# Decoder layer on eight cores: paired mixing slots, padded products, per-head 64-row products in the recurrence, a longer filler

## The edit

- The slots are reordered to (w, r), (k, g), (v), and two slots share one tanh, one coefficient tile of 64 rows and one wait. Instead of two products for a group of slots there are five for each slot (10, 10 and 5), each 32 rows of output; their tanh is one instruction for a pair. The products with Bp and with tdB run over 128 rows, the added ones zero; that with tdA has 128 output columns, the added ones those of tdB, whose result meets zero rows.
- The coefficients of the fifth slot (v) move behind the products of r and k, its mixing behind level 1.
- The receptance is held once, 128 x 256 without zeros; each level multiplies each head alone, from 64 rows, into banks that stand side by side.
- The diagonal is computed as whole 128x128 score products per head and tile from u*r and the unscaled k, and copied under the identity mask straight from PSUM.
- The gate's first product is split into one with x and one with the mixed part.
- ident is made on GpSimd, shift on VectorE, so each of the 128 rows of "early" has 170 elements of 4 bytes instead of 558; "turn" is issued by ScalarE. The running decay products are all made ahead of the keys.
- The first filler is 4 products, the wait for "turn", and 9 more, instead of 10 and the wait.

```diff
-ORDER = (0, 3, 1, 2, 4)
-W_, R_, K_, V_, G_ = range(NS)
...
-EARLY, NEARLY = _offsets((("ident", P), ("shift", NS * SRC), ("A", NS * LR), ("cols", 10)))
...
+EARLY, NEARLY = _offsets((("A", NS * LR), ("cols", 10)))
...
+        def diagonal():
+            return ps[:, 4 * 512:6 * 512].rearrange("p (n z) -> p n z", n=NH)[:, :, 0:S].rearrange("p n (k t) -> p n k t", k=NK)
...
-            pool.dma_start(turn[:], turn_d).then_inc(d_turn, 16)
+            g.memset(ident[:], 1.0).then_inc(eye_done, 1)
+            pool.wait_ge(eye_done, 1)
+            g.affine_select(ident[:], ident[:], [[-1, P]], ALU.is_equal, 0.0, base=0, channel_multiplier=1).then_inc(eye_done, 1)
...
+            for j in range(LEVELS - 2):
+                if j > 0:
+                    pool.wait_ge(tot_up, j)
+                tv = tot[j][:].rearrange("p (n two) -> p n two", two=2)
+                g.tensor_tensor(tot[j + 1][:], tv[:, :, 0], tv[:, :, 1], ALU.mult).then_inc(tot_up, 1)
...
+            act.dma_start(turn[:], turn_d).then_inc(d_turn, 16)
...
-            def tanh_of(q):
-                s0, s1 = PROJECTED[q]
-                n = (s1 - s0) * SRC
-                act.wait_ge(h_pe, q + 1)
-                for i in range(NS):
-                    src = bank[HB[q]][i * LR:(i + 1) * LR, 0:n] if i < P // LR else bank[HB[q]][0:LR, S:S + n]
-                    last = a.activation(hT[:, s0:s1, :].rearrange("m s (t i) -> m (s t) i", i=NS)[:, :, i], src, ACT.Tanh)
-                last.then_inc(h_done, 1)
-            tanh_of(0)
-            tanh_of(1)
-            tanh_of(2)
+            def coefficients_tanh(k):
+                n = LR * len(SLOTS[k])
+                act.wait_ge(h_pe, k + 1)
+                a.activation(hT[0:n, k, :].rearrange("m (t i) -> m t i", i=NS),
+                             bank[HB[k]][0:n, 0:NS * SRC].rearrange("m (i t) -> m t i", i=NS), ACT.Tanh).then_inc(h_done, 1)
+            coefficients_tanh(0)
+            coefficients_tanh(1)
             act.wait_ge(w1_pe, 1)
-            a.activation(w1[:], bank[3][0:TDR, 0:S], ACT.Tanh).then_inc(w1_done, 1)
+            a.activation(w1[:], bank[2][:, 0:S], ACT.Tanh).then_inc(w1_done, 1)
+            act.wait_ge(w2_pe, 1)
+            a.activation(dec[:], bank[2][:, S:2 * S], ACT.Exp, bias=col["td_miu"]).then_inc(dec_done, 1)
+            act.wait_ge(r_pe, 1)
+            a.activation(rp[:], bank[4][:, 0:S], ACT.Copy).then_inc(r_done, 1)
+            act.wait_ge(k_done, 1)
+            a.activation(kq0[:], kq[:], ACT.Copy).then_inc(kq0_done, 1)
+            a.activation(ur[:], bank[4][:, 0:S], ACT.Copy, scale=col["u"]).then_inc(ur_done, 1)
+            coefficients_tanh(2)
...
+            v.memset(bp[HR:P], 0.0).then_inc(pad_done, 1)
+            v.memset(hT[HR:P], 0.0).then_inc(pad_done, 1)
+            v.memset(hT[LR:HR, MT - 1], 0.0).then_inc(pad_done, 1)
+            dve.wait_ge(d_turn, 16)
+            dve.wait_ge(eye_done, 2)
+            for k in range(MT):
+                n = len(SLOTS[k])
+                eye = lambda o: ident[:, o:o + n * ROWS].rearrange("p (s q) -> p s q", s=n)[:, :, 0:SRC]
+                v.scalar_tensor_tensor(shift[:, SLOTS[k][0] * SRC:(SLOTS[k][-1] + 1) * SRC].rearrange("p (s q) -> p s q", s=n),
+                                       eye(0), turn[:, 1 + k:2 + k].bitcast(F32), eye(1), ALU.mult, ALU.subtract).then_inc(shift_done, 1)
...
+            def slot_input(p):
                 mix_in(p)
                 dve.wait_ge(mixed_done, p + 1)
                 v.tensor_tensor(x5[:, p], mixed[:, p], xT[:, 1:], ALU.add).then_inc(x5_dve, 1)
-            mix_in(G_)
...
-                    rv = rp[:, k].rearrange("p n (b two h) -> p n b two h", two=2, h=h)[:, :, :, 1, :]
-                    later = total(j, k)[:, :, 0].unsqueeze(1).unsqueeze(3).to_broadcast([P, NH, HD // h, h])
+                    rv = odd(rp[:, tile(k)], h)
+                    later = bc(total(j, k)[:, :, 0], [P, HD // h, h])
...
-                    dve.wait_ge(ds_done, 1)
+                    dve.wait_ge(ds_pe, 1)
                     dve.wait_ge(at_dve, MASKED)
-                    v.copy_predicated(at[:].rearrange("p k n t -> p (k n) t"),
-                                      ident.bitcast(I32).unsqueeze(1).to_broadcast([P, NK * NH, P]),
-                                      bc(dsum[:].rearrange("p k n -> p (k n)"), [P, NK * NH, P])).then_inc(at_dve, 1)
+                    v.copy_predicated(at[:], ident[:].bitcast(I32).unsqueeze(1).unsqueeze(1).to_broadcast([P, NH, NK, P]),
+                                      diagonal()).then_inc(at_dve, 1)
             v.tensor_scalar(mask[:], mask_i, 0.0, None, ALU.not_equal).then_inc(mask_done, 1)
...
-            warm(10, 7)
+            warm(4, 7)
             pe.wait_ge(d_turn, 16)
             turn0 = pe.value_load(turn[0:1, 0:1], min_val=0, max_val=NS - 1)
             turns = [(turn0 + s * (B * S % NS)) % NS for s in ORDER]
-            pe.wait_ge(d_early, 16)
+            warm(9, 7)
+            pe.wait_ge(eye_done, 2)
             for k, slots in enumerate(SLOTS):
                 pe.wait_ge(ln_xn, k + 1)
-                t.transpose(bank[k][:, 0:P], xn[:, LN_MIX + k, :], ident)
+                t.transpose(bank[k][:, 0:P], xn[:, LN_MIX + k, :], ident[:]).then_inc(mixT_pe, 1)
+                pe.wait_ge(shift_done, k + 1)
                 c = slice(slots[0] * SRC, (slots[-1] + 1) * SRC)
-                t.matmul(bank[3 + k][:, 0:len(slots) * SRC], xn[:, LN_MIX + k, :], shift[:, c], start=True, stop=True).then_inc(mix_pe, 1)
-            def coefficients(q):
-                s0, s1 = PROJECTED[q]
-                pe.wait_ge(xx_done, s1 // 2 + 1)
-                n = (s1 - s0) * SRC
-                b = bank[HB[q]]
-                t.matmul(b[:, 0:n], A[:, 0:P], xx[:, s0 * SRC:s1 * SRC], start=True, stop=True)
-                t.matmul(b[0:LR, S:S + n], A[:, P:GR], xx[:, s0 * SRC:s1 * SRC], start=True, stop=True).then_inc(h_pe, 1)
+                t.matmul(bank[HB[k]][:, 0:len(slots) * SRC], xn[:, LN_MIX + k, :], shift[:, c], start=True, stop=True).then_inc(mix_pe, 1)
+            def coefficients(k):
+                pe.wait_ge(xx_done, k + 1)
+                for i in range(NS):
+                    for o, p in enumerate(SLOTS[k]):
+                        last = t.matmul(bank[HB[k]][o * LR:(o + 1) * LR, i * SRC:(i + 1) * SRC], A[:, i * LR:(i + 1) * LR],
+                                        xx[:, p * SRC:(p + 1) * SRC], start=True, stop=True)
+                last.then_inc(h_pe, 1)
+            def miu(p):
+                k = p // PAIR
+                pe.wait_ge(h_done, k + 1)
+                t.matmul(MIU[p], bp[:, p, :], hT[:, k, bass.ds(turns[p], S)], start=True, stop=True).then_inc(miu_pe, 1)
+            pe.wait_ge(d_early, 16)
             coefficients(0)
             pe.wait_ge(ln_xn, LN_X)
             for k in range(NK):
-                last = t.transpose(bank[6][:, tile(k)], xn[:, LN_OWN + k, :], ident)
+                last = t.transpose(bank[6][:, tile(k)], xn[:, LN_OWN + k, :], ident[:])
             last.then_inc(own_pe, 1)
             coefficients(1)
-            coefficients(2)
-            def miu(p):
-                t.matmul(MIU[p], bp[:, p, :], hT[:, p, bass.ds(turns[p], S)], start=True, stop=True).then_inc(miu_pe, 1)
             pe.wait_ge(d_bp, 16)
-            pe.wait_ge(h_done, 1)
+            pe.wait_ge(pad_done, 3)
             miu(W_)
+            miu(R_)
             pe.wait_ge(own_done, 1)
             pe.wait_ge(d_proj, 16)
-            t.matmul(bank[3][0:TDR, 0:S], W["tdA"], xT[:, 1:], start=True, stop=False)
-            pe.wait_ge(h_done, 2)
-            miu(R_)
+            pe.wait_ge(mixT_done, MT)
+            t.matmul(bank[2][:, 0:S], tdA, xT[:, 1:], start=True, stop=False)
             pe.wait_ge(mixed_done, W_ + 1)
-            t.matmul(bank[3][0:TDR, 0:S], W["tdA"], mixed[:, W_], start=False, stop=True).then_inc(w1_pe, 1)
+            t.matmul(bank[2][:, 0:S], tdA, mixed[:, W_], start=False, stop=True).then_inc(w1_pe, 1)
             miu(K_)
-            pe.wait_ge(h_done, 3)
-            miu(G_)
             pe.wait_ge(w1_done, 1)
-            t.matmul(bank[3][:, S:2 * S], W["tdB"][0:TDR], w1[:], start=True, stop=True).then_inc(w2_pe, 1)
+            t.matmul(bank[2][:, S:2 * S], W["tdB"], w1[:], start=True, stop=True).then_inc(w2_pe, 1)
             pe.wait_ge(x5_dve, 1)
             t.matmul(bank[4][:, 0:S], W["WrT"], x5[:, R_], start=True, stop=True).then_inc(r_pe, 1)
             pe.wait_ge(x5_dve, 2)
             t.matmul(bank[6][:, 0:S], W["WkT"], x5[:, K_], start=True, stop=True).then_inc(k_pe, 1)
-            miu(V_)
+            miu(G_)
+            coefficients(2)
...
-                        pe.wait_ge(r_done, NH)
+                        pe.wait_ge(r_done, 1)
...
-                    both = rp[:, k].rearrange("p n t -> p (n t)")
```

(134 more changed lines are left out.)

29 lines of the change are left out of this document (10 added, 19 removed).

## The computation

```python
x_last = concatenate([zeros_like(x[:, :1]), x[:, :-1]], axis=1)     # x is layer-normed
b_a = x_last - x
xx = x + b_a * miu_x
h = tanh(xx @ A).reshape(5, B * T, 32)                              # A: 128 x 160
miu = einsum('smk,skc->smc', h, Bp).reshape(5, B, T, C) + lam       # Bp: 5 x 32 x 128
x5 = x[None] + b_a[None] * miu
w_in, k_in, v_in, r_in, g_in = (x5[0], x5[1], x5[2], x5[3], x5[4])
w = td_miu + tanh(w_in @ tdA) @ tdB
k = k_in @ Wk.T * exp(minimum(w, 0.0))
v = v_in @ Wv.T
r = r_in @ Wr.T
g = tanh(g_in @ Wg1) @ Wg2
# per head (2 heads of 64), T = 256 steps: y_t = r_t (S + u k_t v_t);  S <- S * exp(w_t) + k_t v_t
y = wkv6(r, k, v, w, u)
...
return yn * g @ Wo.T                                                # yn: y normed per head
...
x = x + attn(layernorm(x)); x = x + xattn(layernorm(x), ctx_1024, mask); x = x + ffn(layernorm(x))
```

## Baseline

| what | value |
|---|---|
| time, median of 3 runs | 76.58 us (75.91 to 76.83) |
| profiled execution: span of its slowest core, core 7 | 74.4 us |
| spans of its 8 cores | 69.4 to 74.4 us |
| PE busy over the span of core 7 | 66.8 us (90%) |
| clock of core 7, 40 slices of 1.86 us | full in slices 0 to 3, half in 4 to 14, full after |
| TensorE from 4 to 6 us, from 6 to 8 us | busy 0.82 us, 0.83 us |
| first filler, 10 products of 128x512 (L908) | 0.94 to 4.82 us |
| input "early" (ident, shift, A, columns) | 279 KB, 4.6 us to landing |
| input "turn", issued by GpSimd | 4.7 us to landing |
| DMA engines | busy until about 21 us, then idle |
| interleaving tanh of the 5 slots (L394) | x15 in all, 0.25 to 0.35 us each on core 6 |
| keys scaled on GpSimd (L349) | 378 ns each, 13 in all |
| score product of a late level (L978), 2 products of 128 columns, full clock | 0.64 us |
| 4 products of 64 columns (L1025), full clock | 0.84 us |

### Its profile

How to read it: one execution, slowest core, us unless ns; L and a number is a source line. 1 busy time by engine, 2 the same in 40 slices (tenths; PEclk the granted TensorE clock), 3 DMA queues, 4 the chain that set the end, 5 groups by cost and what they waited for, 6 DMA issues and landing times.

```text
span 74.4 us, 1293 instructions; the slowest of 8 cores (69.4 to 74.4 us)
## 1 busy us (share of the span) xinstructions
PE 66.8 (90%) x384; PEld 50.6 (68%) x384; DVE 47.5 (64%) x178; ACT 35.3 (47%) x105; POOL 27.6 (37%) x56
## 2 busy tenths in 40 slices
PE   4951999999999999999999689869999999999960
PEld 2311866326556967959765289449999999999940
DVE  0056850243615996882997974845999999576970
ACT  6000368806242677165346778012964294856300
POOL 4650300000004765872699985581000003347000
PEclk9999555555555559999999999999999999999999
DMA  0997999999920000000000000000000000000002
GB/s 4 213 175 261 279 316 286 335 347 327 352 117 0 0 0 4 0 9 9 0 0 0 0 0 0 0 0 9 0 0 0 0 0 4 9 0 0 0 0 71
DMA packets 2231, 5.81 MB, mean 78 GB/s; under 512 B 272, under 2 KB 912, under 8 KB 2224
## 3 DMA queue, kind: packets, MB, share of 16 engines
q1 hardware_dynamic: 2192, 5.73, 25.5%
q0 software_dynamic: 32, 0.00, 0.0%
HBM read 5.60 MB, written 0.13 MB: 77 GB/s over the span
## 4 chain that ended last, share of the span: by engine, by line
PE 77%; DVE 9%; DMA 6%; POOL 2%; issue 1%; SPq 1%; DVEq 0%
PE ps L1144 11%; PE ps L978 8%; PE ps L942 7%; DMA xnat<-in_x 6%; PE ps L1134 5%; PE ps L1133 5%; PE ps L1132 5%; PE ps L1102 3%; PE ps L1084 3%; PE ps L930 2%; DVE nmax L693 2%; DVE xn L541 2%; PE ps L931 2%; PE ps L960 2%; PE ps L958 2%; POOL rstd L325 2%
## 5 line engine op out<-in xcount | busy, mean ns | idle before, releaser
L355 POOL TENSOR_TENSOR wl<-wffn,wh 128x256 fp32r<-128x256 f32 x15 | 10.5, 728 | 1.2 <-ACT wh L428 1.2
L1144 PE MATMUL ps<-wffn,aa 128*128 128x128 f32 x72 | 10.5, 276 | 0.0
L1132 PE MATMUL ps<-xfh,wh 128*128 128x256 f32 x30 | 9.6, 319 | 0.0
L1144 PEld LDWEIGHTS ps<-wffn,aa 128*128 128x128 f32 x72 | 9.3, 192 | 0.2 <-DVE aa L855 0.2
L504 ACT ACTIVATE sg<-ps 128x256 f32<-128x256 f32 x16 | 5.9, 384 | 7.1 <-PE ps L1134 7.0
L1134 PE MATMUL ps<-xfh,wl 128*128 128x256 f32 x30 | 8.5, 285 | 0.0
L1133 PE MATMUL ps<-xfl,wh 128*128 128x256 f32 x30 | 8.5, 282 | 0.0
L855 DVE TENSOR_TENSOR aa<-sg,ps 128x256 f32<-128x256 f32 (+1 forms) x17 | 6.7, 399 | 1.4 <-PE ps L1144 0.7
L341 POOL TENSOR_TENSOR tot<-tot 128x128 f32<-128x128 f32 (+5 forms) x6 | 1.8, 296 | 14.5 <-DVE kq L606 14.5
L908 PE MATMUL ps<-junk 128*128 128x512 bf16 x19 | 6.2, 478 | 0.9 <-DVE junk L544 0.9
L871 DVE SCALAR_TENSOR_TENSOR xtok<-ps,r_tw,xtok 128x128 f32<-128x128 f32 x20 | 6.0, 344 | 0.8 <-PE ps L1144 0.8
(11 more groups left out here) (191 smaller groups left out, 134.1 us busy)
## 6 DMA issues: line engine op xcount, KB each, us to landing
wffn<-in_wffn SPq DMA_DIRECT2D x6, 576.0 KB, 11.7
proj<-in_proj SPq DMA_DIRECT2D x1, 497.0 KB, 6.6
post<-in_post SPq DMA_DIRECT2D x1, 416.0 KB, 7.5
early<-in_early SPq DMA_DIRECT2D x1, 279.0 KB, 4.6
ctxT<-in_ctxT SPq DMA_DIRECT2D x1, 256.0 KB, 7.9
xmix<-in_x_mix SPq DMA_DIRECT2D x1, 192.0 KB, 2.8
ints<-in_ints SPq DMA_DIRECT2D x1, 162.0 KB, 6.8
xnat<-in_x SPq DMA_DIRECT2D x1, 128.0 KB, 4.6
```

The lines of the kernel that those rows point to most:

```text
L355: g.tensor_tensor(wl[:, e - WHOLE], wffn[:, e, 0:2 * C], wh[:, e - WHOLE].bitcast(F32), ALU.subtract).then_inc(wl_done, 1)
L1132: t.matmul(dst, hi, xfh[:], start=True, stop=False)
L1144: last = t.matmul(y_at(e, h), aa[:, e % DEPTH, tile(h)], wffn[:, e, 2 * C:3 * C], start=e <= E, stop=e != E)
```

## Measured

New time over old: 0.920, so faster.

The changed kernel takes 70.33 us (70.01 to 71.05), the kernel before in the same comparison 76.70 us: ratio 0.920, 95% interval 0.912 to 0.929. The profiled execution took 70.36 us; its slowest core, core 2, spans 68.6 us, and the eight cores lie between 67.5 and 68.6 us, where they lay between 69.4 and 74.4 us. In the experiments further down the clock fell on a varying number of cores per execution; since that is the effect under study, every median there counts all executions.

The account below looks back on a forecast made before the run. TensorE was taken as the bound from about 7 to 32 us. The gate product would come near 23.3 us, 8.9 us earlier, giving 76.6 - 8.9 = 67.7 us, between 64.3 and 71.6 us.

Parts of the forecast that it names:

- Full clock at the start: TensorE before the first transpose: smaller early input and three more fillers close most of the idle gap, all cores at full clock.
- a fall near 13 us: TensorE's clock falling on one core for ten microseconds, as on core 6 before: 2 to 4 us come back.
- Start of the stretch: First transpose, waiting for the token input: the smaller early input lets the tokens land about 0.7 us sooner.
- the way to a slower time: Fillers behind a late turn input, clock falling anyway, more and smaller products at half clock through the levels: 79.5 us; chance 0.02.
- First level: After two activations, one full-clock product and the key scaling, the first level comes at about 13 us, against 23.14 us.
- Two tanh for fifteen: In the mixing, two paired tanh replace fifteen; the product ending at 12.4 us on core 6 should end near 10.7.
- Levels: From first level to gate product: 6.5 us at full clock, plus heads apart, gate products, diagonal, v's mixing: about 10 us.
- keeping the heads apart: In the levels, separate heads add 0.2 us a level if they follow one another; overlapping gains 1 to 2 us more.
- The sum: Gate product near 23.3 us, 8.9 us earlier, so the whole kernel takes 76.6 - 8.9 = 67.7 us.
- the tail of 42.2 us: Behind the gate product, to the end of the kernel: both cores compared before need the same 42.2 us.

## Looking back

### Why the prediction was right, and where its steps were off

**The main cause is TensorE's clock, and two parts of the change hold it.** Before, TensorE idled from 4.8 to 7.15 us between its first filler and the first transpose; its clock fell to half at about 7.8 us on the slowest core and stayed there until 28 us, in the stretch in which TensorE sets the pace. These are windows of that core, core 7 (stretch, length, then busy time and instructions of PE, PEld, DVE, ACT, POOL, granted clock, DMA share, GB/s):

```profile
6.00:8.00 2.00, 0.83 (x5) 0.70 (x6) 1.58 (x9) 0.26 (x1) 0.56 (x1) 0.88 0.85 261
8.00:10.00 2.00, 2.00 (x12) 1.77 (x12) 1.42 (x5) 0.66 (x3) 0.17 (x1) 0.50 1.01 310
...
26.00:28.00 2.00, 2.00 (x8) 1.26 (x6) 1.87 (x6) 1.45 (x5) 1.33 (x5) 0.50 0.00 0
28.00:30.00 2.00, 1.93 (x15) 1.65 (x14) 1.24 (x5) 1.63 (x6) 1.11 (x5) 1.00 0.02 4
```

On core 3 the clock was not up even for the filler (10 products in 4.45 us, 445 ns each) and came up only near 27 us. After, every core is at full clock from about 11 us to the end. The kernel before with only six more filler products took 72.3 us, with only its mixing products padded to the whole array 71.4 us, with both 68.4 us, against 76.4 to 76.8 us before and 70.3 us for the change. So the clock is worth 8.0 us, and the other parts of the change take 1.9 us of that back: 1.2 us by the place of the filler, as told below, and about 0.7 us by the rest. The changed kernel without its padding took 79.5 us: the clock then fell in the middle of the levels on one to three cores in four of five executions.

Of the clock gate, which grants TensorE its full or its half clock, the Trainium skill says, in "TensorE: Matmul & The Clock Gate", section Part 1: "the default state is throttled, and activity releases the throttle". The runs agree: in the changed kernel with the filler of before, TensorE idle from 6 to 8 us cost the clock, 0.64 and 0.51 in the two windows of 2 us after it. They also show that an engine that the profile calls busy need not get the full clock: on core 7 of the kernel before TensorE was busy for 2.00 of 2.00 us in every window from 8 to 28 us, with a granted clock of 0.50. With zero rows and columns added to the mixing products, and nothing else changed but the clearing of those rows and the wait for it, the clock was back at about 17 us.

**Full clock at the start: missed until about 11 us, held after it, and the reason only half named.** I expected full clock on all cores from the smaller input and the longer filler. On core 2 TensorE waited 1.89 us after the first four fillers, the nine behind the wait ran at half clock, and full clock came only at about 10.5 us; on the eight cores it came between about 8 and 11 us. From there on it held on all of them, which is where the gain lies. But I gave the padding no part in it and took a fall near 13 us as bad luck of single cores. Without padding it is common: in the kernel before with the filler alone four of eight cores had it in the profiled execution.

**Start of the stretch: wrong by 1.7 to 2.4 us.** I had the first transpose near 6.4 us, because the input is smaller. The tokens did come sooner on five of the eight cores, by 0.3 to 1.0 us (their statistics began at 5.37 us instead of 5.98 us on core 0), and later on three, by 1.0 to 2.0 us (on core 2 at 7.45 us instead of 5.91 us). But TensorE was not there: it had waited for the turn input, and nine fillers at half clock held it until 8.1 to 8.8 us. I had named this as the way to a slower time and left it out of the sum. With all fillers, sixteen, ahead of that wait the kernel took 69.1 us, 1.2 us less.

**First level: forecast about 13 us, measured 17.3 us.** Of the 4.3 us, 2.4 us are the late start. About 0.9 us are the three transposes with their shift products, still at half clock on core 2 (0.60 us each; 0.31 us at full clock on core 6). The last term I had simply left out: g's mixing (0.43 us) and the coefficients of the fifth slot (0.58 us) stand between the product of k and the first level.

**Two tanh for fifteen: right, its size nearly so.** In the kernel before with filler and padding ten of the tanh stood in the chain, from 8.99 to 11.97 us; in the changed kernel the two that take their place need 0.38 us each, and neither stands in the chain of core 2, as TensorE has other products meanwhile. From the first transpose to the end of the second product with tdA I expected 4.3 us and measured 5.4 us (8.77 to 14.13 us), 0.9 us of it by half clock; the kernel before with filler and padding needs 6.1 us (7.15 to 13.29 us).

**Levels: forecast 10 us, measured 9.2 us, near only because two errors offset each other.** The base of that sum, the old levels at full clock, I put at 6.5 us by halving what had run at half clock. With filler and padding in the kernel before they took 8.0 us at full clock: the chain there passes through GpSimd's keys ahead of the second level (the decay products and keys at 16.45 and 17.07 us, 0.36 and 0.40 us long), and the score products of the second and third level, 1.05 and 0.85 us at half clock, still took 0.83 and 0.73 us. I also charged each level 0.2 us for keeping the heads apart, and there was no such cost. A late level of before took 0.64 us at full clock, the four products of 64 rows 0.59 us; the last six levels together take 3.46 us in the chain instead of 4.22 us. The Trainium skill, "TensorE: Matmul & The Clock Gate", Part 3, says that products in different row groups run at the same time, and the trace agrees: the products of the two heads start in pairs, 7 ns apart (core 2, from 22.53 us), while four products of 64 columns over all 128 rows start one by one and took 1.03 us in the same kernel (L1043). What does lengthen the levels, from 8.0 us in the kernel before at full clock, is other work of TensorE put among them. This is the window of the levels in the changed kernel (core 2; stretch, length, then busy time and instructions of PE, PEld, DVE, ACT, POOL, granted clock, DMA share, GB/s):

```profile
17.31:26.51 9.20, 8.73 (x85) 6.82 (x85) 6.19 (x19) 5.97 (x21) 3.94 (x14) 1.00 0.47 167
```

And this is the same window in the kernel before with filler and padding, core 4:

```profile
16.30:24.29 7.99, 7.38 (x47) 5.79 (x47) 7.50 (x23) 5.22 (x17) 5.97 (x19) 1.00 0.60 208
```

TensorE is busy 8.73 us instead of 7.38 us: the gate's products in two halves (0.9 us more), v's mixing (0.63 us), v's own products (0.64 us instead of 0.45 us, twice), and the diagonal as scores (0.50 us instead of 0.34 us, where I had charged 0.6 us more). VectorE (7.50 to 6.19 us) and GpSimd have less to do, but apart from the keys ahead of the second level the chain goes through neither in these windows.

**The sum.** The gate product was forecast at 23.3 us and came at 26.5 us, and the tail of 42.2 us was right to 0.1 us. That is 3.2 us too early. The time was 2.6 us over the forecast of 67.7 us, inside its range. Most of the difference between 3.2 and 2.6 us is that the time lay 2.2 us above the slowest span before and only 1.7 us above it after, which I had not forecast. The direction and the size rest on the clock, which was read rightly from two cores of one trace; the misses were in the start, in what the padding does, and in the terms of the levels. The slower outcome that I had priced at 79.5 us, low clock through the levels, is what the changed kernel without its padding shows (79.5 us); that the two numbers meet is chance. I had given a slower time 0.02, and what kept it away was the padding, to which I had given no part.

**What stays open.** That zero rows and columns hold or bring back the clock is shown in three pairs of kernels; why they do is not. Which of the three padded kinds (Bp, tdA, tdB) is needed was not tried, nor the paired slots, the heads apart and the diagonal one by one. Together they and the reordering leave the changed kernel 0.7 us behind the kernel before with filler and padding, once both have all their filler ahead (69.13 against 68.42 us; the two come from different comparisons, and against the kernel before in each the ratios are 0.904 and 0.896 with intervals that overlap, so this rest is small and not sure). Why the low clock lasts 20 us once it falls amid the 64-row levels is not shown.

### What to carry to other kernels

Where TensorE is the bound and a stretch takes about twice its usual time, compare one product of known size in both stretches before counting instructions, and trust it over a clock listed as 1.000. The cure can be work that computes nothing: filler up to the first real product, and zero rows and columns so that small products use the whole array; test each on its own, since here one line gave 4.2 us. Put filler ahead of a wait for an input, not behind it, so that a late input does not push the filler over the real work.

### What the runs showed of the hardware beyond expectation

**The granted clock in the records can be wrong for a whole core.** Core 3 of the kernel before is listed at full clock, though it is as slow as the cores that are not:

```profile
core 3: 74.2 us, clock 1.000
```

The product for r on that core (start us, busy us, engine, line, operation):

```profile
20.41 1.22 PE L960 MATMUL ps<-x,proj 128*128 128x256 f32 x2
```

The same product in the kernel before with filler and padding:

```profile
14.74 0.59 PE L967 MATMUL ps<-x,proj 128*128 128x256 f32 x2
```

It takes twice the time at a listed clock of 1.000. The length of a product says which clock it had. So it is for the first fillers too: 447 ns each in the changed kernel, listed at 1.00.

**Work that is wider is not dearer.** The first two products with Bp took 1.06 us together over 128 rows in the changed kernel, and 1.06 us over 64 rows without the padding; the next one took 0.43 us over 128 rows and 0.63 us over 64 (core 2, full clock in both). The zero rows cost no time on TensorE, and the spans of cores at full clock are the same with and without them.

**A fall on few cores sets the time of nearly all executions.** In the changed kernel without padding 8 of 40 core executions fell (five executions of eight cores), and the cores that did not ended at 67.4 to 69.2 us. The metric is the slowest core, so four of five executions paid for it in full.
